# Upper halves of the second sort's keys carried to PSUM by ScalarE before each exchange; rows weighed batch by batch between these copies

### Which function is being tuned?

```python
row, col = (edge_index[0], edge_index[1])
messages = x[col]
gate = messages @ W_gate.T + b_gate
h = messages @ W_lin.T + b_lin
g = gate[:, 0]
seg_max = jax.ops.segment_max(g, row, num_segments=n)
e = jnp.exp(g - seg_max[row])
denom = jax.ops.segment_sum(e, row, num_segments=n) + 1e-16
attn = (e / denom[row])[:, None]
pooled = jax.ops.segment_sum(attn * h, row, num_segments=n)
y = pooled @ W_out.T + b_out
out = layernorm(x + y)
```

### Which lines change?

In the second sort (h = 1) ScalarE first copies the upper half of the keys from SBUF to PSUM, in the bank that otherwise takes the transposes, and VectorE's minimum and maximum read the lower half in SBUF and the upper in PSUM. This goes for all "short" steps, for "turned" and "rows" steps but the first one after a transpose, and for the first "rows" step of k = 7: 254 steps, of which 42 are "short". Steps of kind "big" and "signs" stay as they were. ScalarE, which weighed up to six batches at the start of a round and the rest in the slices, now weighs three, and one in each of the slices 0 to 6, before the slice's copies.

```diff
+def in_bank(step):
+    h, g, k, kind, n = step
+    return h == 1 and (kind == "short" or kind in ("turned", "rows") and n > 0 or kind == "rows" and k == LOG_COLS)
...
+        def upper_keys(g, k, kind, n):
+            a, span = (turns if kind == "turned" else rows)[1][n % 2], span_of(k, kind, n)
+            cols = cols_of(1, g, k)
+            halves = a[:, cols].rearrange("p (a t j) -> p a t j", t=2, j=span)
+            return halves[:, :, 1, :], turn_bank[g][:, 0:(cols.stop - cols.start) // 2].rearrange("p (a j) -> p a j", j=span)
...
+            def copy_keys(h, g, k, kind, n):
+                if kind in ("forth", "back"):
+                    copy_turned(h, g, k, kind, n)
+                    return
+                if in_bank((h, g, k, kind, n)):
+                    act.wait_ge(*((steps_done[1][g], late_done[g]) if late_done[g] else (keys_built, 1)))
+                    upper, into = upper_keys(g, k, kind, n)
+                    act.activation(into, upper, ACT.Copy).then_inc(uppers_copied[g], 1)
+                late_done[g] += 1
...
-                for b in range(1, min(6, many)):
+                for b in range(1, min(3, many)):
                     weigh_batch(c, b)
                 for j in range(NB):
-                    if 6 <= 5 + j < many:
-                        weigh_batch(c, 5 + j)
+                    if 3 + j < many:
+                        weigh_batch(c, 3 + j)
                     if j == PLACES_AT - 2 and prepared_in(r) is not None:
                         copy_prep(prepared_in(r))
-                    for step in turnings(sort_slice(late_order, r, j)):
-                        copy_turned(*step)
+                    for step in sort_slice(late_order, r, j):
+                        copy_keys(*step)
...
+            def exchange_with_bank(g, a, b, k, kind, n):
+                uppers_used[g] += 1
+                dve.wait_ge(uppers_copied[g], uppers_used[g])
+                _, upper = upper_keys(g, k, kind, n)
+                va, vb = (v[:, cols_of(1, g, k)].rearrange("p (a t j) -> p a t j", t=2, j=span_of(k, kind, n)) for v in (a, b))
+                lower = va[:, :, 0, :]
+                mirrored = SHORT[n][1] == SHORT[n][0] - 1 if kind == "short" else k == LOG_COLS and n == 0
+                dve.tensor_tensor(vb[:, :, 0, :], lower, upper[:, :, ::-1] if mirrored else upper, ALU.min)
+                return dve.tensor_tensor(vb[:, :, 1, :], va[:, :, 0, ::-1] if mirrored else lower, upper, ALU.max)
...
-                if kind == "short":
+                if in_bank((h, g, k, kind, n)):
+                    ins = exchange_with_bank(g, a, b, k, kind, n)
+                elif kind == "short":
```

More of the change, by code:

```diff
@@ L241, in blocks_of, with span_of @@
     return lo, hi - 1 if h == 0 and g == 1 and k in ALONE else hi
+def in_bank(step):
+    h, g, k, kind, n = step
+    return h == 1 and (kind == "short" or kind in ("turned", "rows") and n > 0 or kind == "rows" and k == LOG_COLS)
+def span_of(k, kind, n):
+    if kind == "short":
+        return 1 << SHORT[n][1]
+    return 1 << (min(k - LOG_COLS, LOG_ROWS) if kind == "turned" else LOG_COLS) - 1 - n
 def turnings(steps):
@@ L403, in graph_attention @@
             [[sem(f"{name}{h}{g}") for g in range(2)] for h in range(SETS)] for name in ("steps_done", "turned", "turn_copied", "part_stored"))
+        uppers_copied, keys_built = [sem(f"uppers_copied{g}") for g in range(2)], sem("keys_built")
         columns_kept, sums_zeroed, ends_kept = sem("columns_kept"), sem("sums_zeroed"), sem("ends_kept")
@@ L692, in copy_turned @@
                 act.activation(upper[1], upper[0], ACT.Copy).then_inc(turn_copied[h][g], 1)
+            late_done = [0, 0]
+            def copy_keys(h, g, k, kind, n):
[7 more added lines that the diff above has]
+                late_done[g] += 1
+                if kind == "big" and 1 << k - LOG_BIG - 1 - n >= JOINT[1]:
+                    late_done[1] += 1
             for b in range(table_upto(0)):
@@ L764, in _ @@
             copy_prep(1)
-            for step in turnings(late_order[:FIRST_AHEAD]):
-                copy_turned(*step)
+            for step in late_order[:FIRST_AHEAD]:
+                copy_keys(*step)
             copy_prep(2)
-            for step in turnings(late_order[FIRST_AHEAD:SORT_AHEAD]):
-                copy_turned(*step)
+            for step in late_order[FIRST_AHEAD:SORT_AHEAD]:
+                copy_keys(*step)
             for r in range(ROUNDS):
@@ L1082, in build_keys @@
                         dve.tensor_tensor(keys_i[0:n, cols], part_i[0:n, cols], dst_i[h][0:n, cols], ALU.bitwise_or)
-                dve.drain()
+                if h == 0:
+                    dve.drain()
+                else:
+                    dve.drain().then_inc(keys_built, 1)
             def prepare(c, chosen_rounds):
@@ L1186, in exchange_turned @@
                 return dve.tensor_tensor(vb[:, :, 1, :], in_bank[:, :, 0, :], copied[:, :, 1, :], ALU.max)
+            uppers_used = [0, 0]
+            def exchange_with_bank(g, a, b, k, kind, n):
[7 more added lines that the diff above has]
+                return dve.tensor_tensor(vb[:, :, 1, :], va[:, :, 0, ::-1] if mirrored else lower, upper, ALU.max)
             def exchange(a, b, cols, span):
```

### What did one profiled run look like?

How to read it: one execution, slowest core, us unless ns; L and a number is a source line. 1 busy time by engine, 2 the same in 40 slices (tenths; PEclk the granted TensorE clock), 3 DMA queues, 4 the chain that set the end, 5 groups by cost and what they waited for, 6 DMA issues and landing times.

```text
span 2452.7 us, 29464 instructions
## 1 busy us (share of the span) xinstructions
PE 1247.6 (51%) x5869; PEld 1074.2 (44%) x5869; DVE 1657.0 (68%) x6840; ACT 663.8 (27%) x2203; POOL 1663.0 (68%) x1728
## 2 busy tenths in 40 slices
PE   6710555454554544576655434544354434543678
PEld 5500454444444433565555433433343434433564
DVE  8997878887778884586676544555456544654687
ACT  3320233222232222303324222322232222322316
POOL 1008777777777777777777777777777777777306
PEclk8755555665566566666666656666566665666669
DMA  3022222222222222233222222222222222222234
GB/s 136 1 109 67 53 54 54 55 53 54 53 53 55 53 56 60 55 99 118 55 55 56 55 55 55 55 56 55 55 55 56 55 55 55 55 55 54 69 114 141
DMA packets 92110, 156.63 MB, mean 64 GB/s; under 512 B 29193, under 2 KB 61301, under 8 KB 91431
## 3 DMA queue, kind: packets, MB, share of 16 engines
q0 software_dynamic: 53152, 110.66, 20.1%
q1 hardware_dynamic: 38056, 43.90, 5.3%
q10 hardware_dynamic: 732, 0.20, 0.0%
HBM read 134.36 MB, written 20.28 MB: 63 GB/s over the span
## 4 chain that ended last, share of the span: by engine, by line
POOL 54%; issue 21%; DVE 16%; PE 6%; DVEq 2%; DMA 1%; ACT 0%; POOLq 0%; ACTq 0%; SPq 0%
POOL ring L604 54%; DVE nodes_sb L1311 5%; PE bank L968 4%; DVE first_keys L1191 2%; DVE first_keys L1192 2%; DVE spread L1306 1%; DMA ring<-node_table,gather_at 1%; PE bank L949 1%; DVE stats L1360 1%; DVEq L1300 1%; PE bank L852 0%; DVE late_keys L1353 0%; DVE first_keys L1185 0%; DVE first_keys L1186 0%; PE bank L876 0%
## 5 line engine op out<-in xcount | busy, mean ns | idle before, releaser
L604 POOL DMA_INDIRECT ring<-node_table,gather_at x1661 | 1611.2, 970 | 669.7 <-issue 502.9
L968 PE MATMUL bank<-ring,spread 128*128 x3712 | 800.9, 394 | 354.8 <-DVE nodes_sb L1311 312.2
L968 PEld LDWEIGHTS bank<-ring,spread 128*128 128x128 f32 x3712 | 721.7, 294 | 413.6 <-issue 406.6
L1306 DVE TENSOR_SCALAR spread<-iota_row,places 128x128 f32<-128x128 f32 x1856 | 558.5, 302 | 328.4 <-PE bank L968 301.7
L1311 DVE SCALAR_TENSOR_TENSOR nodes_sb<-nodes_sb,drops,bank 128x130 f32 x1856 | 646.9, 349 | 5.9 <-issue 3.5
L734 ACT ACTIVATE ring<-ring,weights 128x129 f32<-128x129 f32 x1664 | 501.7, 391 | 3.6
L775 ACT ACTIVATE weights<-bank 128x40 f32<-128x40 f32 x42 | 8.5, 203 | 957.1 <-PE bank L930 957.1
L916 PE MATMUL bank<-ident,ring 128*40 128x128 f32 x42 | 15.5, 369 | 433.5 <-DMA ring<-node_table,gather_at 433.1
L1276 DVE TENSOR_TENSOR_SCAN run_max<-pen,bank 40x128 f32<-40x128 f32 x42 | 17.3, 411 | 316.3 <-PE bank L916 316.3
L916 PEld LDWEIGHTS bank<-ident,ring 128*40 128x40 f32 x42 | 5.0, 120 | 442.4 <-issue 442.4
L1191 DVE TENSOR_TENSOR late_keys<-late_keys 128x256 f32<-128x256 f32 x251 | 105.6, 421 | 3.0
(11 more groups left out here) (190 smaller groups left out, 1214.6 us busy)
## 6 DMA issues: line engine op xcount, KB each, us to landing
ring<-node_table,gather_at POOLq DMA_INDIRECT x1661
ring<-kept_sums SPq DMA_DIRECT2D x14, 455.0 KB, 5.5
node_table<-ring SPq DMA_DIRECT2D x1, 6347.7 KB
nodes_sb<-in_x SPq DMA_DIRECT2D x10, 625.0 KB
kept_sums<-nodes_sb SPq DMA_DIRECT2D x2, 2600.0 KB, 8.8
ring<-in_x SPq DMA_DIRECT2D x10, 448.0 KB, 6.4
out<-ring SPq DMA_DIRECT2D x10, 448.0 KB
k<-sorted_keys SPq DMA_DIRECT2D x126, 20.0 KB
```

Of the source, the lines that this page charges most:

```text
L604: pool.indirect_dma_start(out=chunk_rows[c % RING][:, t, :], out_offset=None, in_=table[:, :], in_offset=bass.IndirectOffsetOnAxis(ap=gath ...
L968: last = pe.matmul(tile_ps(slot), lhsT=spread[:, slot, :], rhs=ring[:, bass.ds(got[slot], ROW)], start=True, stop=True)
L1306: return dve.tensor_scalar(spread[:, slot, :], iota_row[:, :], places[r % 2][:, t:t + 1], None, ALU.is_equal)
```

### How long did it take before?

| | |
|---|---|
| median of 3 runs | 2456.11 us |
| profiled execution, own time | 2454.35 us |
| its span | 2452.7 us |
| GpSimd busy | 1663.0 us (68%) |
| VectorE busy | 1657.0 us (68%) |
| TensorE busy (matmul) | 1247.6 us (51%) |
| ScalarE busy | 663.8 us (27%) |
| chain that ended last | POOL 54%, issue 21%, DVE 16%, PE 6% |
| POOL in the chain, by line | L604 (the gathers) 54% |
| mean granted TensorE clock | 0.627 |

### Faster or slower?

New time over old: 1.0063, so slower.

The changed kernel took 2468.71 us (median of five, 2466.24 to 2469.37) against 2456.11 us. The recorded ratio, over all runs of both, is 1.0063, with a 95% interval of 1.0041 to 1.0085 (the medians alone give 1.0051). It is slower by 0.5 to 0.6%, where 1.3% faster was forecast. The 26 runs of the kernel before on record fall into two groups, 2443.69 to 2449.44 us and 2454.65 to 2459.95 us; the changed kernel is slower than either.

What follows compares the result with a forecast made beforehand. The prediction took GpSimd's gathers to bound the kernel: 2456 us, less 33 us of gather lengthening, plus 2 us of stalls, gave 2425 us. It expected 2410 to 2450 us, 8 times in 10.

Steps and rivals of the forecast that it cites:

- GpSimd's gathers alone set the pace before: From first gather to last, only GpSimd holds itself; the end moves one to one with the sum of 1661 gathers.
- lengthened gathers cost 38 us, of which about 33 would go: 1661 gathers at 0.023 us extra, nearly all while VectorE sorts; big steps and signs keep about 5 us.
- Two operands in SBUF on VectorE lengthen the gathers: VectorE's exchanges with both operands in SBUF keep GpSimd from SBUF; later rounds' adds reading PSUM cause no such loss.
- The new copies fit on ScalarE: 254 added copies, about 0.39 us each, or 98 us on ScalarE, which has the room.
- Most copies hide behind the other half's exchange: In the second sort the two halves alternate, so most copies cost VectorE no waiting.
- where a half runs alone VectorE loses 2 to 3 us per round: Where one half runs alone, hand-overs ahead of exchanges cost VectorE an estimated 2 to 3 us more per round.
- VectorE has about 2.5 us per round to spare: VectorE waits 3.5 us per round for gathers, which get about 1 us per round faster; slack given as 2.5.
- starts 20 us behind and may lag half a round: VectorE, about level with GpSimd, starts some 20 us behind; the ring lets it lag about half a round.
- the 2 us for stalls: Term added to the forecast time for stalls, with VectorE about level with GpSimd in the rounds: 2 us.
- The strongest way to a slower kernel: Fifteen hand-overs cost VectorE 7.5 us per round; GpSimd waits 5 us in 13 rounds: 2488 us. Slower overall: 0.08.
- the TensorE clock: Rival raised with the experiments: lower clock at 500 to 700 us (0.52, before 0.57) holds rounds up; no chance given.

### Why was the prediction wrong: the kernel got slower although the gathers got faster?

**The main cause.** ScalarE works its list off in order. A new copy of upper keys to PSUM, for which VectorE waits, now stands in it behind the copy of the other half's transposes, and that one waits for TensorE, which makes the transposes only after a batch of tile sums. VectorE waited 87.1 us for these key copies, 51.7 of them in this way, up to 4.8 us at a time. That made VectorE, not the gathers, set the pace of the rounds in which the second sort runs; GpSimd found no free ring place for 50.7 us (3.0 before), more than its gathers had gained. With nothing changed but the place of the transposed copies in ScalarE's list, this wait fell back to 3.0 us and the kernel took 2421.87 us instead of 2468.71.

Point by point:

- *GpSimd's gathers alone set the pace before, and lengthened gathers cost 38 us, of which about 33 would go.* The pace was read rightly, and the sum fell from 1611.2 to 1579.0 us, by 32.2. That the size fits so well is partly luck: 15.8 us of it are one gather of 16.7 us in the execution that was profiled. A profile of the same exchanges in SBUF, with only the weighing order changed, has 1601.3 us, and against that the gain is 22.3.
- *Two operands in SBUF on VectorE lengthen the gathers.* Right, but shown for a third of the sum only. With all copies and waits kept but the operands back in SBUF, the gathers' sum rose from 1579.0 to 1590.1 us, 11 of the 32 us, 10.2 of them in the rounds. Over the short steps ahead of the rounds, with the exchanges equally close, gathers take 1.03 or 1.04 us with both operands in SBUF and 0.94 or 0.95 with one in PSUM. The Trainium skill, SBUF — State Buffer, section "Who interferes with whom", says that a VectorE instruction with two SBUF inputs contends with a GpSimd instruction that reads SBUF, and that one with at most one such input, outside the two-port modes, doesn't; these two differences agree with it. The far longer gathers (16.7 us over the short steps of the kernel before, 6.8 us over a later run with only the weighing order changed) were seen only over exchanges with both operands in SBUF, but not over every such run; what brings them on is open.
- *The new copies fit on ScalarE and the exchange costs VectorE no more.* Right as to busy time: 97.3 us of copies on an engine that was 27% busy, and 415 for 421 ns on VectorE.
- *Most copies hide behind the other half's exchange; where a half runs alone VectorE loses 2 to 3 us per round.* This step failed. From 300 to 920 us VectorE waited 77.6 us in 12 rounds for them, 6.5 us per round. The estimate looked at the two halves on VectorE and at the length of a copy, and not at what stands ahead of a copy in ScalarE's list. With the transposed copies held back the waits come to 31.7 us in the same stretch, 2.4 to 2.6 us per round over its 12 to 13 rounds, which is the estimate; so the size given was that of a kernel with another order.
- *VectorE has about 2.5 us per round to spare, starts 20 us behind and may lag half a round, so stalls come to 2 us.* The allowance was about right and was overdrawn, and with it the 2 us for stalls, measured 47.7, is the term of the sum that was mis-sized: 39.8 us of waits for gathers in the 12 rounds before (3.3 per round) stood against 77.6 us of new waits. The mean distance of rounds 0 to 12 went from 51.3 to 54.0 us, and GpSimd's stalls grew by 47.7 us. The sum then reads 32.2 + 2.7 + 1.4 - 47.7, or 11 us slower, where it had said 31 faster.
- *The strongest way to a slower kernel: hand-overs showing in full, 7.5 us per round, 2488 us.* It had the consequence (the ring fills, GpSimd waits for used tiles) and nearly the size per round, with another cause: bare hand-overs are only 16.5 of the 87.1 us.

Weighing row batches in step with the slices, the change's other half, did not move the time as far as can be seen: alone it gave 1.0007 (0.9983 to 1.0030). Nor was it the TensorE clock: from 500 to 700 us the changed kernel had 0.52 of the full clock and 148 gathers, and with both operands back in SBUF 0.58 and 146.

### What carries over to other kernels?

When an engine with spare time gets a job on which another engine waits, read what stands ahead of that job in its instruction list, above all items that themselves wait for a third engine: 97 us of copies on an engine idle for over 70% brought 47.7 us of new stalls for some 36 us saved, until one kind of copy was moved a few places down its list. A copy that waits for something slow can go right before its own consumer's turn, and not where its input is requested, as it did here. And before counting a gain on the pacing engine in full, compare the new waits per round of the next one (6.5 us here) with its slack per round (3.3 us).

### What did the runs show of the hardware?

- GpSimd's indirect gathers take 1.03 or 1.04 us over a 16 us run of VectorE minima and maxima with both inputs in SBUF (the weighing order alone; one of eleven 1.43 us with the operands put back), and 0.94 or 0.95 us over the same run with one input in PSUM.
- Over such a run with both inputs in SBUF one gather took 16.7 us in the kernel before; in that stretch the core moved 4 GB/s instead of 53. The same run had none in two other profiles, and one of 6.8 us came over a later run of 20 exchange instructions. When a long one comes, no run here shows.
- A float32 minimum or maximum of 128x256 costs the same with one input in PSUM (415 and 412 ns) as with both in SBUF (421 and 417 ns).
- A hand-over from VectorE over a ScalarE copy back to VectorE, with nothing in the way, leaves VectorE idle for 0.52 us: the copy starts some 0.05 us after the exchange's end by the profile, takes 0.39, and the next exchange starts 0.1 us after it.
